# The sum for the skip connection, moved from the end of a VectorE period to the middle of the next

## The diff under test

In `dve_period`, `add_skip` (skip = rows + gathered column, one instruction on a pair) was the last step of the period and acted on the pair that had just entered. It now stands between `scale_product` and `second_state`, one period later, and acts on the pair that entered one period before. Nothing else differs.

```
@@ dve_period @@
                 p = pair(i, q, 4)
                 if p is not None:
                     scale_product(p)
+                p = pair(i, q, 1)
+                if p is not None:
+                    add_skip(p)
                 p = pair(i, q, 2)
                 if p is not None:
                     second_state(p)
...
                 p = pair(i, q, 5)
                 if p is not None:
                     add_last(p)
-                p = pair(i, q, 0)
-                if p is not None:
-                    add_skip(p)
-
```

## The computation

```
edge_index = jnp.stack([src, dst])
h = jnp.maximum(_layernorm(x, axis=-1), 0.0)
x = x + _L0_gnn_ref(h, edge_weight, src, dst)
h = jnp.maximum(_layernorm(x, axis=-1), 0.0)
x = x + _L1_gnn_ref(h, edge_index, ...)
h = jnp.maximum(_layernorm(x, axis=-1), 0.0)
x = x + _L2_gnn_ref(h, edge_index, L2_gnn_W, L2_gnn_b)
h = jnp.maximum(_layernorm(x, axis=-1), 0.0)
x = x + _L3_gnn_ref(h, edge_index, ...)
return x
```

## The kernel as it stood

| what | before |
|---|---|
| time, median of 3 runs | 4206.47 us (4205.41 to 4206.63) |
| profiled execution, its own time | 4206.85 us |
| span of the profile | 4205.1 us |
| PE (TensorE) busy | 3651.8 us, 87% |
| DVE (VectorE) busy | 3249.7 us, 77% |
| POOL (GpSimd) busy | 2733.6 us, 65% |
| ACT (ScalarE) busy | 2262.1 us, 54% |
| in 2300 to 2600 us, a stretch of the nodes pass: PE, DVE, POOL, ACT busy | 287.27, 236.69, 224.65, 215.76 us of 300 |

### Its profile

How to read it: one execution, slowest core, us unless ns; L and a number is a source line. 1 busy time by engine, 2 the same in 40 slices (tenths; PEclk the granted TensorE clock), 3 DMA queues, 4 the chain that set the end, 5 groups by cost and what they waited for, 6 DMA issues and landing times.

```text
span 4205.1 us, 76474 instructions
## 1 busy us (share of the span) xinstructions
PE 3651.8 (87%) x19345; PEld 2940.3 (70%) x19345; DVE 3249.7 (77%) x9593; ACT 2262.1 (54%) x5640; POOL 2733.6 (65%) x4487
## 2 busy tenths in 40 slices
PE   7995999966589994567997999999999999999998
PEld 6774777744378883445886877777878777777876
DVE  8998777758778884877884878787878778887877
ACT  6773666631123331112333777777767777777776
POOL 3443888867566643656663777777767777777775
PEclk9997999987889997778998999999999999999999
DMA  1001666646735536994443444445454444444443
GB/s 38 0 0 55 211 207 210 211 137 227 253 88 153 175 123 163 246 278 103 109 105 114 158 161 161 164 157 167 157 176 153 165 168 157 166 161 162 161 165 112
DMA packets 297107, 638.85 MB, mean 152 GB/s; under 512 B 86686, under 2 KB 176725, under 8 KB 280662
## 3 DMA queue, kind: packets, MB, share of 16 engines
q1 hardware_dynamic: 212374, 380.00, 26.7%
q0 software_dynamic: 84672, 258.17, 21.0%
HBM read 404.34 MB, written 233.72 MB: 152 GB/s over the span
## 4 chain that ended last, share of the span: by engine, by line
PE 25%; issue 21%; POOL 18%; DVE 15%; DMA 15%; ACT 4%; DVEq 1%; POOLq 1%; SPq 0%; ACTq 0%
DMA got<-table,node_now 12%; PE bank L1490 5%; PE bank L1377 4%; POOL left L759 3%; PE bank L1420 3%; POOL got L834 2%; POOL got L888 2%; PE bank L1211 2%; PE bank L1391 2%; POOL rstd L903 2%; PE bank L1415 2%; PE bank L1405 2%; PE bank L1478 2%; DVE left L2104 2%; DVE W_mask L1656 2%
## 5 line engine op out<-in xcount | busy, mean ns | idle before, releaser
L1490 PE MATMUL bank<-W_av,turned 128*128 128x256 f32 x3136 | 822.0, 392 | 2.0 <-DVE pre L2115 1.4
L1490 PEld LDWEIGHTS bank<-W_av,turned 128*128 128x128 f32 x3136 | 563.4, 196 | 119.7 <-issue 10.6
L888 POOL DMA_INDIRECT got<-table,node_now x392 | 465.9, 1189 | 143.9 <-issue 110.5
L1077 ACT COPY got<-bank 128x256 f32<-128x256 f32 x392 | 145.8, 372 | 705.2 <-PE bank L1420 674.5
L834 POOL DMA_INDIRECT got<-column,rec_land x294 | 334.6, 1138 | 193.9 <-issue 80.8
L1478 PE MATMUL bank<-ident,left 128*128 128x128 f32 x2352 | 316.8, 282 | 98.9 <-DVE left L2083 59.6
L1517 PE MATMUL bank<-W_head,hidden 128*128 128x256 f32 x1568 | 396.1, 382 | 4.5 <-ACT hidden L1114 4.5
L1312 PE MATMUL bank<-W_mask,rows 128*128 128x256 f32 x1568 | 380.4, 386 | 0.0
L1504 PE MATMUL bank<-turned,W_gcn 128*128 128x256 f32 x1568 | 372.9, 381 | 1.4 <-ACT turned L1095 1.4
L1478 PEld LDWEIGHTS bank<-ident,left 128*128 128x128 f32 x2352 | 266.9, 144 | 150.6 <-DVE left L2083 78.2
L2083 DVE TENSOR_TENSOR left<-left,got 128x512 f32<-128x512 f32 x392 | 270.1, 689 | 83.3 <-ACT left L1124 79.4
(11 more groups left out here) (242 smaller groups left out, 9716.4 us busy)
## 6 DMA issues: line engine op xcount, KB each, us to landing
got<-in_x SPq DMA_DIRECT2D x196, 256.0 KB, 3.0
out<-got SPq DMA_DIRECT2D x28, 1024.0 KB
rows<-out SPq DMA_DIRECT2D x28, 1024.0 KB, 6.4
out<-pre SPq DMA_DIRECT2D x28, 1024.0 KB
out<-got SPq DMA_DIRECT2D x28, 768.0 KB
state<-resid SPq DMA_DIRECT2D x21, 1024.0 KB
table<-got SPq DMA_DIRECT2D x21, 1024.0 KB
rows<-state SPq DMA_DIRECT2D x21, 1024.0 KB, 8.2
```

The lines of the kernel that those rows point to most:

```text
L888: nc.gpsimd.indirect_dma_start(got[:, g, :], None, table, bass.IndirectOffsetOnAxis(ap=node_now[:, g, N_LAST:N_LAST + 1].bitcast(I32), axi ...
L1490: last = pe.matmul(o, turned[:, 2 * place + t, c * P:(c + 1) * P], weight[:, c, :], start=(c == 0), stop=(c == 1 and bias is None))
```

## Measured

Slower: a run takes 1.0% more time than it did.

| what | after |
|---|---|
| time, median of 4 runs | 4248.74 us (4236.25 to 4253.69) |
| time of the kernel before beside it, median of 4 runs | 4205.94 us (4200.49 to 4206.63) |
| ratio after to before | 1.0100, 95% interval 1.0083 to 1.0117 |
| profiled execution, its own time | 4236.25 us |
| span of the profile | 4234.5 us |

The change makes the kernel slower by 42.8 us. The execution with the profile is the fastest of the four and shows 29.4 us of it (4234.5 against 4205.1 us of span).

The account below looks back on a forecast made before the run. No single engine was taken to bound the nodes pass. Gains of 3 x 0.6 us less 0.7 us, net 1.1 us in 100, made some 20 us over 1,900 us, halved to 10 us: 4196 us, range 4166 to 4224.

Parts of the forecast that it names:

- The gain: Nodes pass, gather arriving last: additions and scaled product reach TensorE 0.6 us earlier, three times in 100 us.
- the loop from the gather's arrival over the second state to a later gather: Nodes pass, via moments and GpSimd: still has the sum in it, gains nothing; nearly as long, so half the gain taken.
- The loss: Nodes pass, ScalarE's rows arriving last: the sum follows that wait, delaying the second state up to 0.69 us, once in 100 us.
- The rival that the prediction named for the slower side: Second-state loop paces the pass: 0.69 us lost in about 40 periods, 28 us slower, 4234 us; slower by over 0.2%: 0.23.

## Review

### Why the prediction was wrong

The prediction was 4196 us with a range of 4166 to 4224; measured was 4248.74 us, slower where a small gain was forecast.

The main cause of the measured outcome is twofold, and both parts were measured alone. First, the sum left VectorE's idle time, where it ran while VectorE waited for ScalarE, and entered a closed loop: second state, moments, scale on GpSimd, rows on ScalarE, next addition on VectorE. With it the loop takes 9.13 us a turn (one addition to the next in the chain after), longer than the 8.97 us that TensorE needs for a period (one set of transposes to the next in the chain before). So nearly every period became at least that long: 87 of 185 took under 9.05 us before, 2 of 183 after. With the loads of rows held to about the same later moment under both orders, the old order took 4157.1 us and the new one 4198.4 us: 41 us for the order alone. Second, the loads of state rows wait for the sum, so they and the stores behind them were issued later, onto gathers; with the old order and only the loads delayed to about where the change puts them, the kernel took 4235.0 us, 25.7 us over before. On top of that the order's share is 0.45% (ratios 1.0100 and 1.0055). The 41 and the 25.7 us do not add up to the 42.8 us; how the two act together in the change itself was not measured.

- **The gain: where the gather arrives last, what TensorE waits for comes 0.6 us earlier, 1.8 us in 100.** This step failed. TensorE's wait for the additions went only from 59.0 to 57.5 us in 1,800 us, with fewer waits, 26 for 41, but a longest of 3.9 us for 2.8 us. Later loads and stores on the gathers may be a reason, but that is not shown: only the slowest gather grew, from 10.2 to 10.8 us, and fewer took over 8 us to land, 30 of 366 after and 61 of 371 before. Nor was there a gain in the time without that: with the loads held in both, the sum put right behind the first addition took 4171.0 us against 4157.1 us for the old order.
- **No gain for the loop from the gather's arrival over the second state to a later gather, since the sum stays in it.** This holds by the order of the instructions. But it named only the loop that passes a gather. The shorter one, which passes ScalarE's rows instead, was never added up; its parts were in the trace before, and a turn of 8.50 us (an estimate from the chain after, without the sum) plus 0.63 us against TensorE's 8.97 us shows that there was no room for the sum.
- **The loss: where ScalarE's rows arrive last, the sum used to run inside that wait and now delays the second state.** The mechanism is the right one, and the size was wrong. One such wait in 100 us was counted from one stretch of the chain, 0.7 us lost. The trace before had 130 of them in 1,800 us, 7 in 100; after the change there were 203, 11 in 100, and stretches of the chain of several turns were nothing but the loop. The rival that the prediction named for the slower side, 4234 us if the loop over the second state paces the pass, was 15 us short.
- **What the sum releases.** The prediction followed who feeds the sum and who consumes it, and left out that its end also frees the buffer `rows` for the next load. Later loads by themselves cost 25.7 us.

With the sum cut to 8 of 256 columns at its new place, the kernel took 4212.3 us (4209.3 us for the kernel before beside it): most of the loss goes with the sum's duration, and what gain the earlier additions might have brought does not appear even so. A short sum at the old place was not run.

Open: how the load and the store slow a gather was seen only at a few moments. The kernel with the sum right behind the first addition lost as much as the change (4252.8 us) although its loads came only about a microsecond later than before and its chain does not show the loop; holding its loads brought it to 4171.0 us, so most of that loss goes with their moment. Open too is what holds the period with the sum behind both states' moments: that kernel took 4199.0 us, as long as the change with held loads, and its even periods took 9.14 us though the sum is not in this loop.

### What to carry to other kernels

Before moving work out of a wait, add up every closed loop over the engines that the new place lies in, and compare its length with the period that the busiest engine needs: work in a wait is free, while 0.63 us of work in a loop that is only 0.5 us shorter than the period is not. Then look at what the moved instruction's end releases besides its result; a buffer it was the last to read starts a load, and a load that starts elsewhere meets other transfers. Where a run is to show the effect of an order, hold the moment of the loads equal in both kernels, or the one effect hides in the other.

### What the hardware showed that was not expected

The moment at which two plain transfers of up to a megabyte were issued moved the whole kernel by more than the change itself. With VectorE's order untouched, loads and stores a few microseconds later cost 25.7 us (ratio 1.0055), and held some 2 us longer still they gained 55 us (4157.1 against 4212.3 us of the kernel before beside it, ratio 0.9869). VectorE's wait for gathers over the pass went from 254.7 to 300.2 us in the first and to 162.5 us in the second; a gather's median from issue to landing stayed at 5.4 to 5.5 us, and the slowest went from 10.2 to 11.1 and 9.6 us. Which gathers meet the large load counts: before, it is issued ahead of both gathers of a pair, which land after 9.1 and 8.8 us on average; held, it comes some 3 us behind them, they take 4.7 and 5.6 us, and the next pair takes 7.1 and 8.4 us. The large loads themselves took longer to land in both, 9.0 us in place of 6.4 us, and no wait for them shows in the second. What did cost there was the store behind the load: the last addition waits 51.9 us for it from 2300 to 4100 us, a wait that the kernel before does not have.

The Trainium skill, page "DMA: Bandwidth & Descriptors", section "Issuing engines are not separate DMA queues", says that transfers started by different engines run on the same 16 DMA engines and interleave. The traces agree: gathers issued by GpSimd and loads issued by SyncE slow one another, with the numbers above.
